# A decoder layer on one core: the last stage's weights are split in the first stage and loaded during the last attention heads

### What is the reference?

```python
def layer_norm(x):  # no scale, no shift, eps 1e-5
    ...
# 1: linear attention, rotary on the first D // 2 features
Q, K, V = split(x @ W_in.T + b_in)
Q, K = rope(Q), rope(K)
A = sum over tokens of K / max(norm(K), 1e-12) * V
x = layer_norm(x + (A[:, None, :] * Q) @ W_out.T + b_out + x)
# 2: causal softmax attention, x as queries, ctx_2048 as keys and as values
x = layer_norm(x + attention(x, ctx_2048, ctx_2048))
# 3: a soft mixture of low-rank experts
h = relu(x @ W1 + b1)
alpha = softmax(h @ W2 + b2)
vx = einsum('krd,bsd->bskr', V, x)
uvx = einsum('kdr,bskr->bskd', U, vx)
x = layer_norm(x + einsum('bsk,bskd->bsd', alpha, uvx))
```

### What was edited?

The three weights of the last stage are split in the first one: every second token tile of `stage_kv` handles one weight piece (16 in all: 8 of W1, 4 of V with two chunks each, 4 of U) beside its context tile, by the same engines and through the same buffers, and stores both parts in HBM. The SBUF tiles for the parts of W1 and V, and for the first token tile, are set aside ahead of the attention; twelve loads of 1 MB each are issued in its last six heads (one each after heads 58, 59 and 60, three each after 61, 62 and 63), and the first token tile's rows after head 62. `stage_ffn` loads only w2, the second token tile and the two parts of U. It splits no weights.

```diff
--- stage_kv, sync
+                def load_weights(m, w, n):
+                    sp.wait_ge(ck_lo_ready, m + 1)
+                    ...
+                        sp.dma_start(ck_raw, w[bass.ds(n * P, P), :]).then_inc(ck_loaded, 16)
+                def begin_two(pair, w, before):
+                    load_keys(pair * 3, pair * 2)
+                    load_values(pair * 2)
+                    store_keys(pair * 3, pair * 2)
+                    load_weights(pair * 3 + 1, w, pair - before)
...
+                begin_two(0, w1, 0)
+                for w, begin, end in ((w1, 0, C), (v_t, C, C + KR // P), (u_t, C + KR // P, TILES // 2)):
+                    with sp.Fori(max(begin, 1), end) as pair:
+                        load(pair * 2, 0)
+                        store_weights(pair * 3 - 2, pair - 1)
+                        store_values(pair * 2 - 2)
+                        load_keys(pair * 3 - 1, pair * 2 - 1)
+                        load_values(pair * 2 - 1)
+                        load(pair * 2 + 1, 1)
+                        store_keys(pair * 3 - 1, pair * 2 - 1)
+                        store_values(pair * 2 - 1)
+                        begin_two(pair, w, begin)
--- stage_kv, scalar (gpsimd likewise, with root in place of square)
                 with act.Fori(0, TILES // 2 - 1) as pair:
                     split(pair * 2 + 1, pair, 1)
-                    context(pair * 2)
+                    rows(pair * 3)
+                    values(pair * 2)
+                    rows(pair * 3 + 1)
                     square(pair * 2)
                     split(pair * 2 + 2, pair + 1, 0)
-                    context(pair * 2 + 1)
+                    rows(pair * 3 + 2)
+                    values(pair * 2 + 1)
                     square(pair * 2 + 1)
--- stage_attention, sync
+        AHEAD_ORDER = ((0,), (1,), (2,), (3, 4, 5), (6, 7, 8), (9, 10, 11))
+                def load_ahead(pieces):
+                    for piece in pieces:
+                        source, at, column, w, chunks, loaded = ahead.pieces[piece]
+                        sp.dma_start(...).then_inc(loaded, 16)
+                def first_rows_ahead():
+                    for u in range(2):
+                        sp.wait_ge(o_stored[u], 16 * (H // 2) + 16)
+                    sp.dma_start(ahead.x1_rows[:, :], x1[0:P, :]).then_inc(ahead.x1_loaded, 16)
+                    sp.dma_start(ahead.x2_rows[:, 0, :]...).then_inc(ahead.attn_loaded, 16)
                 def period(h, before2, before, after, after2, after3):
                     ...
                         load_shift(after)
                         load_values(after)
+                    if isinstance(n, int) and n >= HEADS - 6:
+                        load_ahead(AHEAD_ORDER[n - HEADS + 6])
+                        if n == HEADS - 2:
+                            first_rows_ahead()
--- stage_ffn, sync
-                load(first_tile)
-                for n in range(len(pieces)):
-                    if n >= 2:
-                        sp.wait_ge(w_lo_ready, n - 1)
-                    sp.dma_start(raw(n), pieces[n][0]).then_inc(w_loaded[n % 2], 16)
-                    if n == 2:
-                        load(place(0, 1))
-                    if n == C - 1:
-                        sp.dma_start(w2[:, :, :]..., w2_t.to_broadcast([P, K * D])).then_inc(consts, 16)
-                sp.wait_ge(w_lo_ready, len(pieces))
+                sp.dma_start(w2[:, :, :]..., w2_t.to_broadcast([P, K * D])).then_inc(consts, 16)
+                load(place(0, 1))
+                for u, source in ((u_hi, u_hi_d), (u_lo, u_lo_d)):
+                    sp.dma_start(u[:, :, :].bitcast(F32), source.rearrange("(c p) d -> p c d", p=P)
+                                 ).then_inc(u_loaded, 16)
--- stage_ffn, scalar
-                for n in range(len(pieces)):
-                    act.wait_ge(w_loaded[n % 2], 16 * (n // 2 + 1))
-                    act.activation(pieces[n][1], raw(n), ACT.Copy).then_inc(w_hi_ready, 1)
--- stage_ffn, vector
                 norm_x2(first_tile)
                 columns_lo(first_tile)
-                for n in range(len(pieces)):
-                    dve.wait_ge(w_hi_ready, n + 1)
-                    dve.tensor_tensor(pieces[n][2], raw(n), pieces[n][1], ALU.subtract).then_inc(w_lo_ready, 1)
                 dve.wait_ge(consts, 48)
-                dve.wait_ge(w_lo_ready, len(pieces))
                 tiles(dve, step)
--- stage_ffn, tensor: the first tile waits for w1_loaded, v_loaded and u_loaded in place of w_lo_ready
```

More of the change, by code:

```diff
@@ L32 @@
 TILES = B * S // P
+ROW_TILES = 3 * TILES // 2
 TPB = S // P
@@ L93, in rsqrt, with stage_kv @@
     return pool.tensor_tensor(mv[:, 3:4], mv[:, 2:3], minus_half[:, :], ALU.pow)
-def stage_kv(nc, sems, a_all, x_t, w_in_t, b_in, rope_rows, ctx_t, ctx_v, k_hi_d, k_lo_d, v_parts_d):
+def stage_kv(nc, sems, a_all, x_t, w_in_t, b_in, rope_rows, ctx_t, ctx_v, w1, v_t, u_t, k_hi_d, k_lo_d,
+             ffn_hi_d, ffn_lo_d, v_parts_d):
     with ExitStack() as stage:
@@ L155, in load, with load_keys, load_values @@
                                  .rearrange("p (f d) -> p f d", f=2)).then_inc(cs_loaded[u], 16)
-                def load_context(t):
-                    sp.wait_ge(ck_lo_ready, t + 1)
+                def load_keys(m, t):
+                    sp.wait_ge(ck_lo_ready, m + 1)
                     sp.dma_start(ck_raw, ctx_t[bass.ds(t * P, P), :]).then_inc(ck_loaded, 16)
+                def load_weights(m, w, n):
+                    sp.wait_ge(ck_lo_ready, m + 1)
+                    if w is v_t:
+                        sp.dma_start(ck_raw.rearrange("p (c r) -> p c r", c=2),
+                                     v_t[bass.ds(n * 2 * P, 2 * P), :].rearrange("(c p) r -> p c r", p=P)
+                                     ).then_inc(ck_loaded, 16)
+                    else:
+                        sp.dma_start(ck_raw, w[bass.ds(n * P, P), :]).then_inc(ck_loaded, 16)
+                def load_values(t):
                     sp.wait_ge(cv_low_ready, t + 1)
@@ L163, in load_context, with store_rows, store_keys, store_weights @@
                                  ).then_inc(cv_loaded, 16)
[L165 to L169, removed]
+                def store_rows(m, hi_d, lo_d, n):
+                    sp.wait_ge(ck_hi_ready, m + 1)
+                    sp.dma_start(hi_d[bass.ds(n * P, P), :], ck_hi[:, :].bitcast(F32)).then_inc(ck_hi_stored, 16)
+                    sp.wait_ge(ck_lo_ready, m + 2)
+                    sp.dma_start(lo_d[bass.ds(n * P, P), :], ck_lo[:, :].bitcast(F32)).then_inc(ck_lo_stored, 16)
+                def store_keys(m, t):
+                    store_rows(m, k_hi_d, k_lo_d, t)
+                def store_weights(m, pair):
+                    store_rows(m, ffn_hi_d, ffn_lo_d, pair)
+                def store_values(t):
                     sp.wait_ge(cv_low_ready, t + 2)
@@ L183, in _ @@
                 sp.wait_ge(w_lo_ready, PIECES)
[L184 to L195, removed]
+                begin_two(0, w1, 0)
[10 more added lines that the diff above has]
+                        begin_two(pair, w, begin)
+                store_weights(ROW_TILES - 2, TILES // 2 - 1)
+                store_values(TILES - 2)
+                load_keys(ROW_TILES - 1, TILES - 1)
+                load_values(TILES - 1)
+                store_keys(ROW_TILES - 1, TILES - 1)
+                store_values(TILES - 1)
+                for stored in (ck_hi_stored, ck_lo_stored):
+                    sp.wait_ge(stored, 16 * ROW_TILES + 16)
+                sp.wait_ge(cv_stored, 16 * TILES + 16)
             @block.scalar
@@ L207, in square, with rows, values @@
                     act.activation(junk[:, :], k_rows[:, :], ACT.Square, accum_out=n2[:, 0:1]).then_inc(squared, 1)
-                def context(t):
-                    act.wait_ge(ck_loaded, 16 * t + 16)
-                    act.wait_ge(ck_hi_stored, 16 * t + 16)
+                def rows(m):
+                    act.wait_ge(ck_loaded, 16 * m + 16)
+                    act.wait_ge(ck_hi_stored, 16 * m + 16)
                     act.activation(ck_hi[:, :], ck_raw, ACT.Copy).then_inc(ck_hi_ready, 1)
+                def values(t):
                     act.wait_ge(cv_loaded, 16 * t + 16)
@@ L229, in _ @@
                     split(pair * 2 + 1, pair, 1)
-                    context(pair * 2)
+                    rows(pair * 3)
+                    values(pair * 2)
+                    rows(pair * 3 + 1)
                     square(pair * 2)
                     split(pair * 2 + 2, pair + 1, 0)
-                    context(pair * 2 + 1)
+                    rows(pair * 3 + 2)
+                    values(pair * 2 + 1)
                     square(pair * 2 + 1)
                 split(TILES - 1, TILES // 2 - 1, 1)
-                context(TILES - 2)
+                rows(ROW_TILES - 3)
+                values(TILES - 2)
+                rows(ROW_TILES - 2)
                 square(TILES - 2)
-                context(TILES - 1)
```

(79 more changed lines are left out.)

4 lines of the change are left out of this document (2 added, 2 removed).

### Where does the old version spend its time?

The page is one execution under the profiler, slowest core; times in us unless marked ns, Lnnn a source line. Parts: engine busy times, 40 slices in busy tenths (PEclk is TensorE's granted clock), DMA queues, the critical chain, the costliest instruction groups (busy, mean ns, idle before and its releaser), DMA issues. The chain is left out here.

```text
span 3388.7 us, 56250 instructions
## 1 busy us (share of the span) xinstructions
PE 3171.3 (94%) x19456; PEld 2628.3 (78%) x19456; DVE 1966.5 (58%) x3312; ACT 1104.6 (33%) x1701; POOL 1340.9 (40%) x669
## 2 busy tenths in 40 slices
PE   6999999986999999997899999999993999999997
PEld 4888888865888888886677777777772788888886
DVE  4554545444333333333566666666654888888887
ACT  3222222223212221221577777777762000000000
POOL 2544444431223222321466666666661122222221
PEclk9999999997999999999899999999996999999998
DMA  6444444444333333332666666666645111121111
GB/s 204 172 166 173 174 174 168 156 152 139 112 124 111 109 120 124 118 111 93 161 158 159 158 159 159 159 158 159 161 108 192 53 62 70 60 74 62 68 68 37
DMA packets 253025, 435.95 MB, mean 129 GB/s; under 512 B 83376, under 2 KB 149552, under 8 KB 252720
## 3 DMA queue, kind: packets, MB, share of 16 engines
q1 hardware_dynamic: 176768, 366.61, 36.2%
q10 hardware_dynamic: 71600, 51.91, 4.6%
q0 software_dynamic: 4608, 16.78, 1.3%
HBM read 291.97 MB, written 143.00 MB: 128 GB/s over the span
## 5 line engine op out<-in xcount | busy, mean ns | idle before, releaser
L875 POOL TENSOR_TENSOR at_w_lo<-at_w_full,at_w_hi 128x1152 f16<-128x1152 f32 x256 | 610.1, 2383 | 319.4 <-ACT at_w_hi L860 316.0
L999 DVE TENSOR_REDUCE at_mx<-at_ps_m 128x1 f32<-128x512 f32 (+3 forms) x768 | 420.2, 554 | 242.8 <-PE at_ps_m L909 138.4
L856 ACT ACTIVATE at_w_full<-at_ps_s 128x512 f32<-128x512 f32 (+3 forms) x768 | 372.5, 486 | 277.4 <-PE at_ps_s L933 183.9
L954 PE MATMUL at_ps_o<-at_v_parts,at_w_hi 128*128 128x195 bf16 x2304 | 409.5, 248 | 1.4 <-POOL at_w_lo L875 1.4
L956 PE MATMUL at_ps_o<-at_v_parts,at_w_lo 128*128 128x130 bf16 x2304 | 387.3, 221 | 0.0
L906 PE MATMUL at_ps_m<-at_k_twice,at_q_split 128*128 128x512 f32 (+2 forms) x768 | 310.0, 405 | 24.9 <-DMA at_k_twice<-k_hi_d 21.8
L927 PE MATMUL at_ps_s<-at_q_split,at_k_twice 128*128 128x512 f32 (+2 forms) x768 | 321.8, 419 | 0.2
L70 PE MATMUL pr_ps_q<-pr_xt_hi,pr_w_hi 128*128 128x256 f32 x1024 | 293.8, 287 | 29.4 <-DVE pr_w_lo L666 29.3
L1364 DVE SCALAR_TENSOR_TENSOR ff_vx<-ff_w_raw,ff_w 128x1024 bf16<-128x1024 f32 x256 | 315.3, 1232 | 4.5
L860 ACT ACTIVATE at_w_hi<-at_w_full 128x1152 f16<-128x1152 f32 x256 | 298.1, 1165 | 8.1
L71 PE MATMUL pr_ps_q<-pr_xt_lo,pr_w_hi 128*128 128x256 f32 x1024 | 291.2, 284 | 0.0
(11 more groups left out here) (159 smaller groups left out, 7298.9 us busy)
## 6 DMA issues: line engine op xcount, KB each, us to landing
at_k_twice<-k_hi_d SPq DMA_DIRECT2D x128, 256.0 KB, 5.4
v_parts_d<-kv_cv_parts SPq DMA_DIRECT2D x32, 780.0 KB, 7.0
at_v_parts<-v_parts_d SPq DMA_DIRECT2D x64, 390.0 KB, 3.3
kv_xt_raw<-in_x_t SPq DMA_DIRECT2D x32, 512.0 KB, 6.6
kv_w_raw<-in_ctx_t SPq DMA_DIRECT2D x32, 512.0 KB, 6.9
kv_w_raw<-in_ctx_v SPq DMA_DIRECT2D x32, 512.0 KB, 6.9
k_hi_d<-kv_ck_hi SPq DMA_DIRECT2D x32, 512.0 KB, 3.6
k_lo_d<-kv_ck_lo SPq DMA_DIRECT2D x32, 512.0 KB, 4.5
```

The lines of the kernel that those rows point to most:

```text
L856: act.activation(w_full[:, p, at + start:at + last], ps_s[slot % 2][:, start - first:last - first], ACT.Exp, scale=DH ** -0.5).then_inc(w_ ...
L875: pool.tensor_tensor(w_lo[:, p, :], w_full[:, p, :], w_hi[:, p, :], ALU.subtract).then_inc(w_lo_ready, 1)
L954: pe.matmul(o_tile(i, VCOLS), w_hi[:, p, at:at + P], v_parts[:, u, j, :], start=opens, stop=False, skip_group_check=True)
L999: dve.tensor_reduce(mx2[:, u, i, x:x + 1], ps_m[(u * M_SLOTS + slot) % 2][:, 0:min(last, (i + 1) * P) - first], AX_X, ALU.max).then_inc(m_ ...
```

### What were the times without the change?

| what | value |
|---|---|
| median of 3 runs | 3385.69 us (3381.33 to 3390.5) |
| profiled execution's own time | 3390.42 us |
| its span | 3388.7 us |
| granted TensorE clock, mean of the span | 0.971 |
| TensorE matmul busy | 3171.3 us (94%) |
| VectorE busy | 1966.5 us (58%) |
| ScalarE busy | 1104.6 us (33%) |
| GpSimd busy | 1340.9 us (40%) |
| mean DMA rate | 129 GB/s |
| load of one context tile, 512 KB, issue to landing, median | 6.9 us |

### Did it help?

The edit saved 1.4% of the run time.

| | before | changed |
|---|---|---|
| median | 3386.48 us (4 runs, 3381.33 to 3390.5) | 3339.27 us (4 runs, 3335.52 to 3339.9) |
| ratio, 95% interval | | 0.9862 (0.9848 to 0.9876) |
| profiled execution: time, span | 3390.42, 3388.7 us | 3339.53, 3337.8 us |
| ScalarE, GpSimd busy | 1104.6, 1340.9 us | 1103.4, 1373.8 us |
| moved by DMA | 435.95 MB | 469.52 MB |

What follows compares the result with a forecast made beforehand. The prediction took the weights' pass to hold the last stage's first tile, with TensorE gapless behind it: 3385.7 us, less 52 for the first tile, plus 1 for the last heads, about 3335 us, range 3324 to 3349.

Steps and rivals of the forecast that it cites:

- The last stage gains 52 us: Start of last stage: VectorE reads the first token tile's hidden sum near 2563.3 us instead of 2615.2, gaining 52 us.
- the weights alone hold the first tile back: Start of last stage: first tile's sum read at 2615.21 us, after the twentieth weight subtraction, though columns were ready at 2556.25.
- all 32 tiles shift with it: Last stage: TensorE is busy without a gap behind the first tile, so its gain shifts all 32 token tiles.
- The parts of the sum: Last stage's start: GpSimd's addition near 2539.8 us, columns near 2549.8, then hidden product 10.5 us plus about 3 for clock.
- the hidden product and its start at the low clock: First tile in last stage: 48 matmuls at 0.22 us each, 10.5 us, plus about 3 us for a low clock.
- The second tile, w2 and U's parts landed under this work: Last stage: the loads of the second token tile, w2 and U's parts land under the first tile's work.
- The first stage hides its part: First stage: per pair of token tiles, one more 6.9 us load and 3.3 us GpSimd subtraction stay hidden.
- The last heads' cost: Attention's last heads: DMA engines get 12.6 MB more, last head's rows queue behind 3 MB; 1 us allowed.
- the strongest rival: First stage: extra load, rounding and subtraction lie bare in 16 pairs, adding 180 us, about 3515 us; slower by over 0.3%: 0.03.

### Why was the prediction right, and where it was off?

The forecast was 3335 us, 51 us less; measured were 47.2 us less, a ratio of 0.9862 (0.9848 to 0.9876). The main cause is the one forecast: the last stage no longer passes its weights through two raw buffers ahead of the first token tile. That pass took 59.0 us, and its removal is worth about 45 us; some 7 us more come from the first tile's rows, which now lie in SBUF when the stage begins, and 4.9 us are paid back in the last heads.

**The last stage gains 52 us: held.** The prediction said that the weights alone hold the first tile back and that all 32 tiles shift with it. Before, VectorE's program had 20 weight subtractions between the first tile's columns (complete when the pass began, at 2556.25 us) and its hidden sum (2615.21 us), and from there on TensorE was nearly always busy, so the whole stage shifts with the first tile. In the changed kernel the sum is read 24.6 us into the stage (23.3 in a second trace) instead of 75.8: 51.3 and 52.5 us. From that point to the last normalisation the stage takes 770.0 and 769.4 us, against 769.6 before. The parts of the sum held too: the rows lay ready, so GpSimd started 6.7 us earlier in the stage; the columns were complete 10.2 us into it (10.4 forecast); the hidden product and its start at the low clock took 14.3 and 13.1 us (13.5 forecast). Inside the last figure two small errors cancel or add by chance: at the full clock a matmul of this product starts every 0.23 us, so 48 take 11.2 us and not 10.5, and the low clock, granted at 0.50 for the product's first 5.7 us in one trace and 3.2 us in the other, added 3.1 and 1.9 us, where about 3 was forecast. The second tile, w2 and U's parts landed under this work, as forecast: TensorE waited for no DMA in the last stage. The pass of 59.0 us gave way to those 14.3 us, which had run beside it before, and that is the 45 us; the 6.7 us of the rows come on top.

**Splitting ahead and loading ahead both have a part in it.** With the parts split in the first stage but loaded at the start of the last one, the kernel took 3352.11 us, 33 us less than before on the same chip, and TensorE waited 16.6 us for W1's last part and 9.8 us for V's. Loading in the last heads brought the other 16 us. With only the first tile's rows put back into the last stage, the kernel took 3341.31 us against 3336.27, about 5 us of the gain; the intervals of the two ratios overlap, but in the traces the first hidden sum is read 30.7 us into the stage, 6.1 and 7.4 us later than in the changed kernel and 45.2 us earlier than before.

**The first stage hides its part: held.** The prediction put nothing on the added loads, roundings and subtractions, and feared 180 us if they lay bare. With the extra rounding, subtractions and stores in the first stage alone, and nothing reading them, the kernel took 3381.05 us against 3385.0, a ratio of 0.9991 (0.9981 to 1.0). TensorE had no gap there, and in the changed kernel the stage's last instruction on VectorE is at 750.84 us, where it was at 751.75. The 180 us of the strongest rival would have shown as a ratio near 1.05.

**The last heads' cost, put at 1 us ("I allow 1 us there"): this term was mis-sized.** It is 4.9 us. From VectorE's division at the end of head 55 (of 0 to 63), ahead of the first weight load, to the start of the last stage the kernel before took 101.86 us and the changed one 106.74 and 106.75. Two things are in it. First, the last head's scores wait for `k_rest`, a load of 256 KB, which lands 12.0 us after its issue instead of 4.8, since it stands behind 3 MB of weights: 1.7 us of wait, and an interval between two divisions of 12.98 us, and 14.45 in the second trace, instead of 11.18. (In the second trace 1.5 us of that are the clock's, see below.) Second, the last head's store is issued while the queue still drains; SyncE waits 4.9 us for it (3.7) instead of 2.2, and the stage starts 6.49 us (5.25) after the last division instead of 3.76. The prediction saw the queue in front of the last head's rows, and did not ask what it does to the last store, on which the barrier between the stages hangs. 51.3 and 52.5 us less 4.9 give 46.4 and 47.6, and the measured gain is 47.2.

**That these waits are the queue's was tested, and the kernel got no faster by it.** With the last heads' `k_rest` issued ahead of the weights it landed in 6.1 us and its wait was gone. The last store's wait was back at 2.2 us too, and the stage started 3.76 us after the last division, though the same bytes were loaded. But the next head's shift row, 4 KB issued behind those weights, was waited for instead, 2.8 us in three heads together; 3.5 of the 4.9 us stayed, and the ratio was 0.9867 (0.9837 to 0.9897). With the first tile's rows loaded four heads earlier, another head waited 3.6 us for its shift row and the kernel gained nothing (0.9868, 0.9847 to 0.9889).

The gap at the stage's start goes with how late the last weight load is issued: 4.5 us after head 61's division the gap is 3.76 us; 11.3 us after it (without the rows' load in the attention) 3.75; 11.6 us (rows loaded four heads earlier) 4.43; 13.7 us (the changed kernel, two traces) 6.49 and 5.25. The rows' load does not lengthen it by itself. What is still queued at the last store does, as far as these five traces go; why the changed kernel's two differ by 1.2 us stays open.

### What carries over to other kernels?

A pass over weights at the start of a stage costs its length, less what of the first tile runs beside it, when the engine that does it has the first tile behind it in its program, however little it is busy in the pass; here 59 us of pass held 20 us of work on VectorE and cost 45. Such work can move to a stage whose bounding engine doesn't wait for the engines that do it, and the loads to the end of the stage before. Price the loads there by what stands behind them in the same queue: the next iteration's small operands, and above all the last store that the barrier waits for.

### What did the runs show of the hardware?

- 256 KB behind 3 MB in SyncE's queue took 12.0 us to land, with the DMA engines busy all the time (share 1.00 to 1.02), against 4.8 us before, without such loads in front. The Trainium skill (DMA: Bandwidth & Descriptors, "Queues, rings and completion order") says that on each DMA engine a queue's descriptors are consumed in ring order; the 12.0 us agree, and so do the 6.1 us when the same load was issued ahead of the weights.
- SyncE was held at the issue of a load. Behind 3 MB of weights, 1 MB of rows and a store, all issued within 4 us, its next issue took 7.24 us (7.49 in the second trace) and 5.87 without the rows, where the changed kernel's other weight loads took 0.4 to 0.6. What comes later in its program was issued later by as much.
- The rate reached in such stretches, by window of the changed kernel (span in us, then busy time of TensorE, its weight loads, VectorE, ScalarE and GpSimd, the granted clock, the DMA share and GB/s):

```profile
2500.00:2520.00 20.00, 18.21 (x169) 14.36 (x168) 8.35 (x18) 14.99 (x24) 13.39 (x7) 1.00 0.91 312
2520.00:2540.00 20.00, 10.47 (x118) 8.88 (x115) 5.74 (x11) 6.74 (x11) 9.61 (x6) 0.88 0.90 333
2540.00:2560.00 20.00, 12.35 (x41) 9.84 (x42) 3.69 (x6) 1.02 (x1) 4.81 (x3) 0.61 0.99 381
```

312, 333 and 381 GB/s; the window of 2558 to 2568 us has 419. The Trainium skill (DMA: Bandwidth & Descriptors, "Specifications") names 435 GB/s as the fabric's ceiling. The windows of this trace lie below it, but one of another does not: the kernel with W1's and V's parts loaded in the last stage shows 451 GB/s from 2550 to 2560 us, while most of w2 arrived. Its DMA share there is 1.07, so the window may count some transfers too high; over the 20 us from 2540 it is 436 GB/s.
- A wait of 1.6 us in the middle of dense work was followed by the lower clock in one trace, and cost more than itself. In the second trace of the changed kernel the window between the divisions of heads 61 and 62 has a mean granted clock of 0.88, so that a part of it ran at the lower level of 1.2 GHz (columns as above):

```profile
2507.73:2522.18 14.45, 12.75 (x106) 9.89 (x105) 3.15 (x6) 9.96 (x17) 9.34 (x4) 0.88 1.01 348
```

TensorE was busy 12.75 us for the same 106 matmuls that took 11.19 in the first trace at 1.00, after nearly the same wait for `k_rest` (1.7 us there). In steps of 1 us the granted clock is 0.90 from 2511 to 2512 us, where the wait ends, 0.50 up to 2515, 0.89 up to 2516 and 1.00 behind it. The run with the rows loaded late shows 0.88 in the same interval, behind a wait of 2.0 us; with the rows loaded four heads earlier it is 1.00 behind a wait of 1.6 us. So the length of the wait alone does not decide it, and what does stays open. The Trainium skill (TensorE: Matmul & The Clock Gate, "Part 1: The HAM clock gate") calls the throttled state the default, released by activity; the rows agree, as the clock is back at 1.00 after dense matmuls.
- Also not expected: a stage that no kernel changed differed by up to 10 us in length from trace to trace, about a fifth of the gain. Marks close to the change (head 55's division to the end) repeat within 2 us.
